# Window attention's heads and the quantised feed-forward in one stage instead of two, the feed-forward's first products behind both heads' products of a step

## The edit

The heads' stage and the feed-forward stage become one, and the transposing stage between them is gone. When a sequence's attention has been added to x and its moments are known (15 steps after its last pair of heads), the feed-forward of that sequence is spread over the following steps: normalise, transpose and split, then one hidden tile a step for six steps, then the sum, the norm and the store. In a step TensorE's order is: both heads' products, the feed-forward's first products of one hidden tile, the product with the values, the feed-forward's second products, the transposition back.

The rest follows from that: a hidden tile now has 256 tokens, not 512 (48 jobs, not 24); SiLU is written with the hyperbolic tangent, with one more VectorE instruction; the subtraction that gives the low part moves from VectorE to GpSimd; the exponential of a pair of heads is two instructions of 512 columns, not one of 1024; the turned scores have one buffer per head instead of two pairs, the heads' output one instead of two; weight codes are loaded at the stage's start and converted at step 20. In the first layer's experts the last two sums to be added get a buffer of their own, so that their loads don't wait.

```diff
-def windowed_heads(nc, m, a):
+def heads_and_feed_forward(nc, m, a):
-    LST, LPV, LCOPY, LBACK, LNORM, LSUM = 11, 12, 13, 14, 15, 16
+    LST, LPV, LCOPY, LBACK, LNORM, LSUM = 11, 12, 13, 13, 14, 15
+    FIRST = PAIRS + LSUM
+    HXN, HTURN, HUP, HHID, HDOWN, HOUT, HADD = 0, 1, 2, 3, 5, 11, 12
+    CONVERT = PAIRS + LST + 1
...
-        s_ps = [ctx.enter_context(nc.psum_tensor(f"ws_ps{k}", [P, 2, T], F32)) for k in range(2)]
-        st_ps = [ctx.enter_context(nc.psum_tensor(f"wst_ps{k}", [P, 2, 2, T], F32)) for k in range(2)]
-        o_ps = [ctx.enter_context(nc.psum_tensor(f"wo_ps{k}", [P, 2, T], F32)) for k in range(2)]
+        s_ps = [bank(f"ws_ps{k}") for k in range(2)]
+        st_ps = [bank(f"wst_ps{k}") for k in range(2)]
+        o_ps = bank("wo_ps")
+        up_ps = [bank(f"qu_ps{k}") for k in range(2)]
+        down_ps = bank("qo_ps")
...
+        def feed(s, lag):
+            n, left = divmod(s - FIRST - lag, PAIRS)
+            return n if left == 0 and 0 <= n < NSEQ else None
+        def hidden(s, lag):
+            n, k = divmod(s - FIRST - lag, PAIRS)
+            return (n, k, n * HIDT + k) if k < HIDT and 0 <= n < NSEQ else None
-        ALL = range(STEPS + LSUM + 1)
+        ALL = range(STEPS + FIRST - PAIRS + HADD + 1)
...
 TensorE:
+            def up(n, k, g):
+                if k == 0:
+                    if n == 0:
+                        pe.wait_ge(low_codes, 1)
+                        pe.wait_ge(high_codes, 1)
+                    pe.wait_ge(xt_low, n + 1)
+                wait(pe, hid_ready, g - 1)
+                for o, base in ((0, 0), (1, UP)):
+                    for kt in range(KT):
+                        for part in range(2):
+                            mm = pe.matmul(up_ps[g % 2][:, o, :], wts[:, base + (kt * HIDT + k) * P:base + (kt * HIDT + k + 1) * P],
+                                           xt[:, n % 2, part, kt, :], start=kt == 0 and part == 0, stop=kt == KT - 1 and part == 1)
+                mm.then_inc(up_done, 1)
+            def down(n, k, g):
+                if k == 0:
+                    wait(pe, down_out, n)
+                pe.wait_ge(h_low, g + 1)
+                for t in range(2):
+                    for part in range(2):
+                        mm = pe.matmul(down_ps[:, t, :], h[:, g % 2, part, t * P:(t + 1) * P], ...)
+                mm.then_inc(down_done, 1)
             for s in ALL:
                 p, q = at(s, 0), at(s, LST)
...
                     for t in range(2):
                         if p:
                             scores(p[0], 2 * p[1] + u, t)
                         if q:
                             turned_scores(*q, 1 - u, t)
+                if job := hidden(s, HUP):
+                    up(*job)
                 if (i := group(s, LPV)) is not None:
...
+                if job := hidden(s, HDOWN):
+                    down(*job)
                 if (i := group(s, LBACK)) is not None:
...
+                if (n := feed(s, HTURN)) is not None:
+                    pe.wait_ge(xn_ready, n + 1)
+                    wait(pe, hid_ready, n * HIDT)
+                    ... four transpositions into up_ps[1]
...
 ScalarE, in this order in a step:
                 if (i := group(s, LCOPY)) is not None:
                     ... copy of the heads' output
                 if q := at(s, LST):
+                    for u in (1, 0):
+                        act.wait_ge(st_done[u], g + 1)
+                        act.activation(probs[:, g % 4, u]..., st_ps[u]..., ACT.Exp, scale=SCALE).then_inc(exp_ready, 1)
+                if job := hidden(s, HHID):
+                    act.copy(h[:, g % 2, 0, :], hid[:, g % 2, :]).then_inc(h_high, 1)
+                if job := hidden(s, HUP):
+                    act.wait_ge(up_done, g + 1)
+                    act.activation(gated[:, g % 2, :], up_ps[g % 2][:, 0, :], ACT.Tanh, scale=half[:, k:k + 1]).then_inc(gated_ready, 1)
...
 VectorE, first in a step:
+                if job := hidden(s, HHID):
+                    dve.wait_ge(gated_ready, g + 1)
+                    wait(dve, h_low, g - 1)
+                    dve.scalar_tensor_tensor(out=gated..., in0=gated..., scalar=1.0, in1=up_ps[g % 2][:, 0, :], op0=ALU.add, op1=ALU.mult)
+                    dve.scalar_tensor_tensor(out=hid..., in0=up_ps[g % 2][:, 1, :], scalar=both[:, k:k + 1], in1=gated..., op0=ALU.mult, op1=ALU.mult)
...
 GpSimd:
+                if job := hidden(s, HHID):
+                    pool.tensor_tensor(h[:, g % 2, 1, :], hid[:, g % 2, :], h[:, g % 2, 0, :].bitcast(F32), ALU.subtract).then_inc(h_low, 1)
...
-def quantised_feed_forward(nc, m):
-    transpose_norm(nc, m, "n3", load, aside=dict(dve=low_codes, act=high_codes))
...
 mixture, the sums to be added at its end:
+            if b >= NSEQ - SUMS:
+                return extra[:, b % SUMS, :], extra_in[b % SUMS], 32
-                if b >= SUMS:
+                if SUMS <= b < NSEQ - SUMS:
                     sp.wait_ge(res.x_final, res.final(b - SUMS))
```

More of the change, by code:

```diff
@@ L992, in mixture @@
         sums_in = [sem(f"sums_in{r}") for r in range(SUMS)]
+        extra_in = [sem(f"extra_in{r}") for r in range(SUMS)]
         o_out = sem("mo_out")
@@ L1080, in load_sums @@
                         row_out(sp, i)
-                if b >= SUMS:
+                if SUMS <= b < NSEQ - SUMS:
                     sp.wait_ge(res.x_final, res.final(b - SUMS))
                 rows = slice((b - PARTS[q][0]) * T, (b - PARTS[q][0] + 1) * T)
-                for k, dst in enumerate((m.branch[:, pair(b)], second[:, b % SUMS, :])):
+                other, arrived, _ = second_sum(b)
+                for k, dst in enumerate((m.branch[:, pair(b)], other)):
                     sp.dma_start(dst.rearrange("p (u d) -> p u d", u=2),
-                                 m.io["sums"][q][k][rows, :].rearrange("(u p) d -> p u d", p=P)).then_inc(sums_in[b % SUMS], 16)
+                                 m.io["sums"][q][k][rows, :].rearrange("(u p) d -> p u d", p=P)).then_inc(arrived, 16)
             for pos in POSITIONS:
@@ L1740, in windowed_heads @@
     SCALE = HD ** -0.5
+    ZERO = 128.0
     JOBS = HEADS1 + 1
@@ L1759, in windowed_heads @@
         inv = sb("winv", [P, 2, 2, 4])
-        s_ps = [ctx.enter_context(nc.psum_tensor(f"ws_ps{k}", [P, 2, T], F32)) for k in range(2)]
-        st_ps = [ctx.enter_context(nc.psum_tensor(f"wst_ps{k}", [P, 2, 2, T], F32)) for k in range(2)]
-        o_ps = [ctx.enter_context(nc.psum_tensor(f"wo_ps{k}", [P, 2, T], F32)) for k in range(2)]
+        codes = sb("codes", [P, CODES], I32)
+        wts = sb("qweights", [P, CODES], F32R)
+        scales = sb("qscales", [P, 2 * HIDT])
+        s_down = sb("s_down", [P, D])
+        half, both = sb("half_scales", [P, HIDT]), sb("scale_products", [P, HIDT])
+        xn = sb("n3_xn", [P, 2, 2 * D])
+        xt = sb("n3_xt", [P, 2, 2, KT, T], F32R)
+        gated = sb("qgated", [P, 2, T])
+        hid = sb("qhid", [P, 2, T])
+        h = sb("qh", [P, 2, 2, T], F32R)
+        s_ps = [bank(f"ws_ps{k}") for k in range(2)]
[3 more added lines that the diff above has]
+        down_ps = bank("qo_ps")
         flags_in = sem("wflags_in")
@@ L1766, in windowed_heads @@
         s_done, top_ready, top_turned, lowest_ready = sem("ws_done"), sem("wtop_ready"), sem("wtop_turned"), sem("wlowest_ready")
-        st_done, exp_ready, pv_done, context_ready = sem("wst_done"), sem("wexp_ready"), sem("wpv_done"), sem("wcontext_ready")
+        st_done = [sem("wst_done0"), sem("wst_done1")]
+        exp_ready, pv_done, context_ready = sem("wexp_ready"), sem("wpv_done"), sem("wcontext_ready")
         back_done, inv_ready, o_out, top_cleared = sem("wback_done"), sem("winv_ready"), sem("wo_out"), sem("wtop_cleared")
+        small, codes_in, low_codes, high_codes = sem("qsmall"), sem("codes_in"), sem("low_codes"), sem("high_codes")
+        xn_ready, turned, xt_high, xt_low = sem("n3_xn_ready"), sem("n3_turned"), sem("n3_high"), sem("n3_low")
+        up_done, gated_ready, hid_ready, h_high, h_low, down_done, down_out = (
+            sem("qup_done"), sem("qgated_ready"), sem("qhid_ready"), sem("qh_high"), sem("qh_low"), sem("qdown_done"), sem("qo_out"))
+        scales_ready, twice = sem("scales_ready"), sem("twice_sigmoid")
+        stored = sem("out_stored")
         x = Residual(nc, ctx, m, "r2", 1)
+        z = Residual(nc, ctx, m, "r3", 1)
         block = ctx.enter_context(nc.Block())
@@ L1804, in load, with store @@
                     load_open(sp, m, qs[r], half, n, stack_in[r])
+            def store(n):
+                sp.wait_ge(z.x_final, z.final(n))
+                sp.dma_start(m.io["out"][n * T:(n + 1) * T, :].rearrange("(u p) d -> p u d", p=P),
+                             m.x[:, n * 2 * D:(n + 1) * 2 * D].rearrange("p (u d) -> p u d", u=2)).then_inc(stored, 16)
+            sp.dma_start(scales[:, :], m.io["scales"]).then_inc(small, 16)
+            sp.dma_start(s_down[:, :], m.io["s_down"]).then_inc(small, 16)
             load(2)
```

(121 more changed lines are left out.)

179 lines of the change are left out of this document (21 added, 158 removed).

## What the kernel has to compute

```python
x = x + layernorm(L0_attn(layernorm(x)))
x = x + layernorm(L0_ffn(layernorm(x)))       # shared and routed experts, two sums added
x = x + layernorm(L1_attn(layernorm(x)))
x = x + layernorm(L1_ffn(layernorm(x)))

def L1_attn(h):
    q, k, v = (split_heads(h @ W + b) for W, b in ((Wq, bq), (Wk, bk), (Wv, bv)))
    ctx = local_attention(q, k, v)            # 128-token blocks with overlapping windows
    idx = global_index(q)                     # first, 62 largest query norms, last
    g = softmax(take(q, idx) @ k.T / sqrt(d)) @ v
    return merge_heads(ctx.at[idx].set(g))

def L1_ffn(x):                                # 704 hidden channels
    W = lambda wq, s: (wq.astype(float32) - 128.0) * s[:, None]
    gate = silu(x @ W(wq_gate, s_gate).T)
    up = x @ W(wq_up, s_up).T
    return (gate * up) @ W(wq_down, s_down).T
```

## Where the time went without the edit

| what | value |
|---|---|
| median of 3 runs | 1260.23 us (1253.13 to 1268.07) |
| the profiled execution's own time | 1260.83 us |
| its span in the profile | 1259.5 us |
| TensorE busy, of the span | 979.0 us (78%) |
| VectorE / ScalarE / GpSimd busy | 917.3 / 699.5 / 637.0 us |
| mean granted TensorE clock | 0.861 |
| last heads' work ends, the transposing stage starts | about 1155.9 us |
| first product of the feed-forward stage | 1168.5 us |

### Profiler output for the unedited kernel

One profiled execution on the slowest core, in us unless ns is written; L12 is line 12 of the kernel. 1 busy time (PEld: TensorE's weight loads), 2 busy tenths in 40 slices (PEclk: granted clock), 3 DMA queues, 4 the chain that ended last, 5 costly groups with the idle time before them and its releaser, 6 DMA issues. The chain is left out here.

```text
span 1259.5 us, 23539 instructions
## 1 busy us (share of the span) xinstructions
PE 979.0 (78%) x6698; PEld 839.1 (67%) x6698; DVE 917.3 (73%) x2691; ACT 699.5 (56%) x1813; POOL 637.0 (51%) x596
## 2 busy tenths in 40 slices
PE   2389999999999976663878998890692888775894
PEld 1279999999999975562767887780482544443774
DVE  4789999999999966877656777873463566754465
ACT  5357677776777745462656765661520344555453
POOL 5567777777777744386687666664200011111032
PEclk9779999999999996775999998995795566886897
DMA  6097000000000009123566775563264131302001
GB/s 225 0 284 212 1 0 0 0 0 0 0 0 0 0 13 344 40 103 120 126 128 116 113 142 102 107 95 88 100 227 111 43 93 53 94 12 77 4 26 42
DMA packets 83369, 102.00 MB, mean 81 GB/s; under 512 B 9925, under 2 KB 73176, under 8 KB 82904
## 3 DMA queue, kind: packets, MB, share of 16 engines
q1 hardware_dynamic: 66680, 80.00, 20.7%
q0 software_dynamic: 16608, 21.01, 10.1%
HBM read 51.47 MB, written 49.22 MB: 80 GB/s over the span
## 5 line engine op out<-in xcount | busy, mean ns | idle before, releaser
L1134 POOL DMA_INDIRECT sums<-y,token_ids x94 | 146.3, 1556 | 69.3 <-ACT y L1211 44.2
L740 POOL TENSOR_TENSOR probs<-probs,inv 128x256 f32<-128x256 f32 (+1 forms) x128 | 125.9, 1002 | 100.3 <-DVE inv L768 100.3
L1429 PE MATMUL up_ps<-up_high_w,xt 128*128 (+1 forms) x440 | 142.5, 367 | 20.3 <-issue 10.2
L819 DVE TENSOR_TENSOR qpart<-qb,trig 64x512 f32<-64x512 f32 x128 | 135.9, 1062 | 7.7 <-ACT qb L686 4.9
L291 POOL TENSOR_TENSOR r_rstd<-r_ve,minus_half 128x2 f32<-128x2 f32 x24 | 17.1, 712 | 229.5 <-DVE r_ve L279 229.5
L724 ACT ACTIVATE probs<-probs,neg 128x128 f32<-128x128 f32 (+1 forms) x256 | 114.0, 460 | 2.3 <-DVE neg L789 2.3
L1844 PE MATMUL ws_ps<-k_stack,q_stack 50*128 50x256 f32 x256 | 73.1, 413 | 52.0 <-DVE wtop L1936 26.9
L1429 PEld LDWEIGHTS up_ps<-up_high_w,xt 128*128 128x128 f32 x440 | 86.1, 203 | 37.9 <-issue 36.5
L1936 DVE TENSOR_REDUCE wtop<-ws_ps 128x2 f32<-128x512 f32 x128 | 82.9, 688 | 33.1 <-PE ws_ps L1844 32.6
L1844 PEld LDWEIGHTS ws_ps<-k_stack,q_stack 50*128 50x128 f32 x256 | 51.1, 258 | 74.9 <-DVE wtop L1936 41.1
L1917 ACT ACTIVATE wprobs<-wst_ps 128x1024 f32<-128x1024 f32 x64 | 65.4, 1024 | 61.8 <-PE wst_ps L1869 61.7
(11 more groups left out here) (246 smaller groups left out, 3482.4 us busy)
## 6 DMA issues: line engine op xcount, KB each, us to landing
sorted<-blank SPq DMA_DIRECT2D x2, 6227.5 KB, 26.5
shared_space<-sorted SPq DMA_DIRECT2D x94, 132.5 KB
qk_scratch<-wqk SPq DMA_DIRECT2D x16, 512.0 KB, 3.3
q_stack<-qk_scratch SPq DMA_DIRECT2D x96, 64.0 KB
k_stack<-qk_scratch SPq DMA_DIRECT2D x96, 64.0 KB
up_raw<-in_up SPq DMA_DIRECT2D x8, 704.0 KB, 9.6
sums<-blank SPq DMA_DIRECT2D x2, 1152.0 KB, 27.4
codes<-in_codes SPq DMA_DIRECT2D x1, 2304.0 KB, 8.4
```

Of the source, the lines that this page charges most:

```text
L740: ins = pool.tensor_tensor(probs[:, j % 4, :, cols], probs[:, j % 4, :, cols], inv[:, j % 4, t:4:2].rearrange("p (u o) -> p u o", o=1).to_ ...
L819: ins = dve.tensor_tensor(qpart[a:a + 64, :].rearrange("p (u t) -> p u t", u=2), qb[z:z + 64, r, :].rearrange("p (u t) -> p u t", u=2), w[ ...
L1134: pool.indirect_dma_start(m.io["sums"][q][j % 2], bass.IndirectOffsetOnAxis(ids[:, tile_number(i) % 8:tile_number(i) % 8 + 1], 0), y[:, i ...
L1429: mm = pe.matmul(out, xt[:, r, part, kt * P:(kt + 1) * P], weights(of, kt), start=kt == 0 and (part, of) == (0, 0), stop=last and kt == KT ...
```

## On the chip

The kernel now needs 1.5% less time.

The changed kernel takes 1242.83 us (median of 14 runs, 1234.41 to 1252.94) beside 1259.91 us for the kernel before; the ratio is 0.9854, 95% interval 0.9832 to 0.9875. The ratio leaves out the one slow run, that of 1252.94 us; by it the gain is about 18 us, by the medians 17.1. The profiled execution has a span of 1238.1 us, 21.4 us less than the 1259.5 us of before.

The account below looks back on a forecast made before the run. It took no engine as full in the heads' stage and TensorE as the feed-forward's bound; 1260 - 105 (old end stretch) + 25 (longer heads) + 3 (weight conversion) + 42 (last feed-forwards, norm) = 1225 us, range 1203 to 1255 us.

Parts of the forecast that it names:

- a sequence of heads with a feed-forward beside it: Merged stage: a sequence takes some 25 us instead of 20, for five sequences, 25 us more.
- the clock would rise: Heads with feed-forward beside them: about 22 us of TensorE a sequence once the clock, before 0.83, is full.
- The slower rival: Merged stage: engines wait for one another, TensorE at half clock, some 40 us a sequence, 1300 us; slower, chance 0.06.
- the last term: Behind the heads: the last two feed-forwards, a chain of short waits with the closing norm, an estimated 42 us.
- The conversion of the weights inside the stage: Merged stage: converting the feed-forward's weights there costs about 3 us.
- 42 - 105: After the heads: the old stretch from about 1155 us to the end, some 105 us, goes; an estimated 42 us stays.

## Review

### Why the prediction was right, and where it was off

The forecast was 1225 us, 35 us less than 1260, within 1203 to 1255 us. The time came to 1242.83 us beside 1259.91 us, 17 to 18 us less: the direction and the range held, and half of the expected gain is missing.

The cause of the gain is the overlap itself. With the feed-forward in the same new form but started only behind the last step of the heads, the kernel took 1322.16 us beside 1258.93 us for the kernel before. So running it beside the heads hides about 80 us, and the new form costs 63 us of them: alone, a sequence's feed-forward takes 18.5 us in it, where the kernel before needed 11.5 us with its transposing stage counted in, which is 56 us for eight. What is left of the 80 us is the gain that was measured. The mechanism of the forecast, feed-forward in the heads' idle time, is the right one.

- That a sequence of heads with a feed-forward beside it would take some 25 us instead of 20, 25 us more for five, was right as a difference: the five took 132.3 us instead of 106.2, 26.1 more. Both levels were higher, 26.5 instead of 21.2 us on average; the forecast had taken its 20 us from one of the fastest stretches. The work in it was sized well: forecast were 22 us of TensorE and 21.5 of VectorE, measured 22.71 and 21.64 of 26.35 us at a granted clock of 1.00. For VectorE that is partly luck, since the half-width instructions took 415 and 484 ns, not half of 751, and the rest less than was estimated. How 25 us follow from 22 and 21.5 the forecast didn't say. Neither engine bounds the sequence alone. With one of VectorE's two instructions a hidden tile left out, 2.25 us a sequence, it took 25.4 us; with half of the feed-forward's first products left out the one sequence that ran at 1.00 in both took 22.43 instead of 24.10 us, and the next four, at 0.76 to 0.88, took 27.4 to 28.9 us.
- That the clock would rise was right. The kernel before ran these sequences at 0.58 to 0.84, the changed one at 0.94 to 1.00. The slower rival, TensorE kept at half the clock through the whole stage, did not happen; half the clock stood, in the profiled execution, for some 10 us behind the last scores. The Trainium skill, "TensorE: Matmul & The Clock Gate", Part 1, says that the default state is throttled and that activity releases the throttle; the trace agrees in that the denser stage has the higher clock (140 products in 22.66 us at 0.58 before, 214 in 26.35 us at 1.00 after), though these rows alone don't tell which brings the other about.
- The step that failed is the last term. The forecast gave 25 us to five feed-forwards beside the heads and 42 us to the last two with the closing norm. That is seven of eight: the sixth got no term of its own. Three lie behind the last event that both kernels have, the transposition of the last sequence's largest scores at 1153.78 us; the split of their transposed x starts at 1157.74, 1185.29 and 1208.57 us. From that event to the end it is 84.3 us, of which the heads' tail had 31.4 before, so three feed-forwards and the norm cost 52.9 us. The closing norm is 11.8 us of it, the eighth feed-forward, alone, 21.0, and the sixth and seventh lengthen the heads' tail by 20.0. If these two cost the same, an estimate, the two last with the norm come to 42.8 us, about what the forecast gave them, and the sixth's 10 us are the miss. That the 42 us fit is partly luck, for they were estimated from no row. A part of the 52.9 us is the clock: where it stayed at 1.00 behind the heads, with only the load of the codes moved, the 84.3 us were 79.6.
- The conversion of the weights inside the stage, put at 3 us, came with a hole that I had not seen: the 2.3 MB of codes were queued ahead of two small loads that TensorE needs, and it stood idle for 8.56 us instead of 1.69. The first two sequences took only 2.4 us longer than before, since the second ran at a clock of 0.81 instead of 0.66. With the codes queued behind the small loads the idle time fell to 2.65 us, and the second sequence took 20.81 us at 0.61 instead of 18.41 at 0.81, so about half of the gain went again. That the 3 us are near the 2.4 is luck, for the 2.4 hold a hole and a rise of the clock that the term left out.

Together, in the profiled executions: 0.8 + 2.4 + 26.1 - 50.7 = -21.4 us. The forecast had 42 - 105 = -63 in the place of -50.7, which is 12.3 of the 13.6 us that are missing there. The profiled execution, 1239.41 us, lies 3.4 us below the median; where the other runs lost these isn't known. Why the clock fell behind the heads in one execution and not in another stays open.

### What to carry to other kernels

When a stage is to run in the idle time of another, price it twice: beside the other stage, by the work of each engine, and alone in its new form, for its last rounds have nothing beside them. Count the rounds: each of them must stand in one of the two terms. Smaller tiles that fit between other work can make the stage far longer where it stands alone (18.5 us instead of 11.5 here), and only what is hidden beyond that is gained. Before removing a wait of TensorE, look at the granted clock of what follows, in more than one execution: a clock that falls can take back a part of what the wait cost.

### What the runs showed of the hardware

- A shorter wait was in part paid back by the clock: with the idle time down from 8.56 to 2.65 us, the sequence behind it ran at 0.61 and took 20.81 us; in six executions with the long wait it ran at 0.78 to 0.91 and took 18.4 to 18.7 us.
- The same work ran at different clocks in different executions: the last 392 products and the closing norm took 84.3 us at a mean clock of 0.81 and 79.6 us at 0.87, a sequence of 214 or 215 products 26.35 us at 1.00, 27.6 at 0.94 and 31.69 at 0.78.
- Fewer products did not make a stretch shorter where the clock was lower: 190 matrix products a sequence took 27.4 to 28.9 us at 0.76 to 0.88, 214 took 26.35 us at 1.00. At 1.00 in both, 24 fewer took 22.43 instead of 24.10 us.
- A 2.3 MB load issued 0.4 us ahead of two small ones on the same queue held TensorE for 8.56 us; issued behind them, 2.65 us.
